# A mixture-of-experts layer with its two matmul layers a tile apart

**Profile.** One profiled execution on the slowest core, in us unless ns is written; L12 is line 12 of the kernel. 1 busy time (PEld: TensorE's weight loads), 2 busy tenths in 40 slices (PEclk: granted clock), 3 DMA queues, 4 the chain that ended last, 5 costly groups with the idle time before them and its releaser, 6 DMA issues.

```text
span 978.6 us, 19417 instructions
## 1 busy us (share of the span) xinstructions
PE 861.2 (88%) x5628; PEld 766.6 (78%) x5629; DVE 589.9 (60%) x1383; ACT 383.5 (39%) x895; POOL 454.3 (46%) x442
## 2 busy tenths in 40 slices
PE   5888979898850899999999998999999899899993
PEld 4777756666550789989988997998899899899893
DVE  5666866767550465665565566556556656656652
ACT  2423454545220334434443443444344344344341
POOL 1644456565663063463453336336333633633633
PEclk9989999999855799999999999999999999999997
DMA  8900213222225324323612522261253252252221
GB/s 351 375 5 19 88 67 122 77 109 89 95 94 122 121 44 111 71 42 49 140 34 44 136 44 42 49 140 33 44 139 50 34 138 44 38 132 46 44 49 21
DMA packets 53851, 85.39 MB, mean 87 GB/s; under 512 B 5312, under 2 KB 45376, under 8 KB 53056
## 3 DMA queue, kind: packets, MB, share of 16 engines
q1 hardware_dynamic: 32736, 56.85, 17.5%
q0 software_dynamic: 19584, 26.67, 16.4%
q10 hardware_dynamic: 1504, 1.56, 0.6%
HBM read 49.67 MB, written 35.38 MB: 87 GB/s over the span
## 4 chain that ended last, share of the span: by engine, by line
PE 57%; DVE 5%; issue 2%; DMA 1%; ACT 1%; DVEq 0%; SPq 0%; POOL 0%; POOLq 0%; ACTq 0%
PE bank L1236 26%; PE bank L1247 20%; PE bank L1249 10%; DVE y L1198 4%; PE bank L1217 2%; DVE hh L1177 1%; DVE hl L1182 1%; ACT y L1144 0%; DMA out<-y,meta_i 0%; DMA xe<-expert_lists 0%; DVEq L1023 0%; SPq L1002 0%; DVE xl L1162 0%; DVEq L1181 0%; ACT xh L1116 0%
## 5 line engine op out<-in xcount | busy, mean ns | idle before, releaser
L1247 PE MATMUL bank<-w2hl,hh 128*128 128x512 f32 x800 | 296.9, 410 | 19.8 <-DVE hl L1182 19.0
L1097 POOL DMA_INDIRECT out<-y,meta_i x104 | 173.1, 1664 | 258.8 <-DVE y L1198 235.3
L1236 PE MATMUL bank<-xh,w1h 128*128 128x256 f32 (+1 forms) x832 | 235.1, 283 | 4.1 <-issue 2.5
L1236 PE MATMUL bank<-xl,w1h 128*128 128x256 f32 (+1 forms) x832 | 235.7, 283 | 0.0
L1236 PE MATMUL bank<-xh,w1l 128*128 128x256 f32 (+1 forms) x832 | 234.6, 282 | 0.0
L1249 PE MATMUL bank<-w2hl,hl 128*128 128x256 f32 x800 | 228.4, 285 | 0.0
L1135 ACT ACTIVATE hid<-bank,b_s 128x256 f32<-128x256 f32 (+1 forms) x416 | 170.4, 464 | 139.5 <-PE bank L1236 132.4
L1247 PEld LDWEIGHTS bank<-w2hl,hh 128*128 128x128 f32 x800 | 155.4, 194 | 58.7 <-DVE hl L1182 25.5
L1236 PEld LDWEIGHTS bank<-xh,w1h 128*128 128x128 f32 x832 | 158.0, 190 | 7.7 <-issue 5.7
L1236 PEld LDWEIGHTS bank<-xh,w1l 128*128 128x128 f32 x832 | 158.2, 190 | 0.0
L1236 PEld LDWEIGHTS bank<-xl,w1h 128*128 128x128 f32 x832 | 157.4, 189 | 0.0
(11 more groups left out here) (152 smaller groups left out, 1138.1 us busy)
## 6 DMA issues: line engine op xcount, KB each, us to landing
xe<-expert_lists SPq DMA_DIRECT2D x53, 265.0 KB, 2.8
w1raw<-in_w SPq DMA_DIRECT2D x9, 1024.0 KB, 6.4
w2raw<-in_w SPq DMA_DIRECT2D x9, 1024.0 KB, 8.8
px<-in_xp SPq DMA_DIRECT2D x4, 1536.0 KB, 10.3
out<-h_all SPq DMA_DIRECT2D x12, 512.0 KB, 2.8
h_all<-in_txt SPq DMA_DIRECT2D x1, 4096.0 KB, 19.7
out<-y,meta_i POOLq DMA_INDIRECT x104, 3.8
h_all<-in_pos SPq DMA_DIRECT2D x1, 1536.0 KB, 18.8
```

What stands on the lines that cost most here:

```text
L1097: nc.gpsimd.indirect_dma_start(out=out, out_offset=bass.IndirectOffsetOnAxis(ap=meta_i[:, s:s + 1], axis=0), in_=y[:, s, :], in_offset=Non ...
L1236: last = nc.tensor.matmul(bank_s[c // 2][:, TILE * (c % 2):TILE * (c % 2) + n], w[:, d, P * c:P * c + P], x[:, d, 0:n], start=(d == 0 and ...
L1247: nc.tensor.matmul(bank_y[s][:], hh[:, c, P * s:P * s + P], w2hl[k][:, c, :], start=(c == 0), stop=False)
```

**Timings so far.**

| what | value |
|---|---|
| median of 3 runs | 977.46 us (976.06 to 985.07) |
| the profiled execution: its time, its span | 980.39 us, 978.6 us |
| TensorE busy | 861.2 us, 88% of the span |
| VectorE, ScalarE, GpSimd busy | 589.9, 383.5, 454.3 us |
| expert stage on TensorE: first transposes, end of the last matmul | 320.89 us, 963.55 us |
| TensorE waiting for `hl` at the second layer (L1247 for L1182) | 19.0 us in 8 waits, longest 2.4 us |
| granted clock of TensorE: mean, 360 to 362 us, 364 to 366 us | 0.94, 0.50, 1.00 |
| splits of weights by GpSimd in the expert stage (L106, L107) | 8 of each |

**Computes.**

```python
def ffn(x, W_gate, W1, b1, W2, b2):          # D = 256, H = 1024, E = 8, K = 2
    gate = jnp.einsum('bsd,de->bse', x, W_gate)
    kth = jax.lax.top_k(gate, K)[0][..., -1:]
    mask = jax.nn.softmax(jnp.where(gate >= kth, gate, -jnp.inf), axis=-1)
    h = jax.nn.relu(jnp.einsum('bsd,edh->bseh', x, W1) + b1)
    y = jnp.einsum('bseh,ehd->bsed', h, W2) + b2
    return (y * mask[..., None]).mean(axis=-2)

h = h + ffn(layernorm(h), W_gate, W1, b1, W2, b2)
```

**Change tried.** TensorE's order becomes: first layer of tile t+1, then second layer of tile t, also where t+1 belongs to the next expert. In the second layer the loop over the eight hidden chunks is outside and that over the two sub-tiles inside, so a chunk pair of `hh` and `hl` comes free as soon as both sub-tiles have used it (`pair_used`), and both sub-tiles end together. All eight rows of `b2` are loaded once. A further copy of the gate weights (`meta_m`) is kept between `meta_n` and `meta_w`. The weights of expert e+2 are cast and split behind the last tile of expert e; those of expert 1 at the start; none in the last two experts.

```diff
+        def each_expert(eng, first, second, behind_first, behind_all):
+            def expert(e, k, another, another_pair):
+                t0 = tile_of(eng, e)
+                t1 = tile_of(eng, e + 1, 1)
+                full = full_of(eng, e)
+                with eng.If(full > t0 + 1):
+                    with eng.Fori(t0 + 1, full) as t:
+                        first(t, e, k, SUB)
+                        second(t, e, k, SUB)
+                with eng.If(t1 > full):
+                    first(full, e, k, 1)
+                    second(full, e, k, SUB)
+                if another:
+                    first(t1, e + 1, 1 - k, SUB)
+                with eng.If(t1 > full):
+                    second(t1, e, k, 1)
+                with eng.If(full + 1 > t1):
+                    second(t1, e, k, SUB)
+                if another_pair:
+                    behind_all(e, k)
+            first(0, 0, 0, SUB)
+            behind_first()
+            pairs_of_experts(eng, expert)
...
         def _(sp):
+            load(0, 0)
+            weights(1, 0)
+            sp.dma_start(b2_s[:], b2.partition_broadcast(P)).then_inc(b2_in, 16)
...
         def _(pool):
+            split_next(1, 1)
+            def expert(e, k, another, another_pair):
+                t0 = tile_of(pool, e)
+                t1 = tile_of(pool, e + 1, 1)
+                with pool.Fori(t0, t1) as t:
+                    tile(t)
+                if another_pair:
+                    split_next(e + 2, k)
...
         def _(dve):
+            dve.wait_ge(b2_in, 16)
+            def first(t, e, k, subs):
                 n = P * subs
+                low_x(t + 2)
+                for q in range(HC // 2):
                     v = slice(2 * q, 2 * q + 2)
                     dve.wait_ge(hid_ready, HC * (t + 1) + 2 * q + 2)
+                    if q < HC // 2 - 1:
+                        dve.wait_ge(pair_used, (HC // 2 - 1) * t + q + 1)
+                    else:
+                        dve.wait_ge(y_done, SUB * t + SUB)
                     nc.vector.tensor_copy(hh[:, v, 0:n], hid[:, v, 0:n]).then_inc(hh_ready, 1)
...
+            def second(after, e, k, subs):
                 for s in range(subs):
                     w = meta_w[:, s, ds(1 + e, 1)]
+                    dve.wait_ge(y1_ready, SUB * after + s + 1)
                     nc.vector.scalar_tensor_tensor(y2[:, s, :], bank_y[s][:, 0:D], w, y1[:, s, :], ALU.mult,
                                                    ALU.add).then_inc(y2_ready, SUB // subs)
...
         def _(pe):
+            def second(after, e, k, subs):
+                for s in range(subs):
+                    pe.wait_ge(y2_ready, SUB * after + s + 1)
+                for c in range(HC):
+                    if c % 2 == 0:
+                        pe.wait_ge(hl_ready, HC // 2 * after + c // 2 + 1)
+                    for s in range(subs):
                         nc.tensor.matmul(bank_y[s][:], hh[:, c, P * s:P * s + P], w2hl[k][:, c, :],
                                          start=(c == 0), stop=False)
                         last = nc.tensor.matmul(bank_y[s][:, 0:D], hl[:, c, P * s:P * s + P], w2hl[k][:, c, 0:D],
                                                 start=False, stop=(c == HC - 1))
+                        if c == HC - 1:
+                            last.then_inc(y_done, SUB // subs)
+                    if c < HC - 1 and c % 2 == 1:
+                        last.then_inc(pair_used, 1)
```

More of the change, by code:

```diff
@@ L100, in build @@
         b1_s = sb("b1_s", [P, E * HC])
-        b2_s = sb("b2_s", [P, 2, D])
-        (w_raw, w_high, w_low, b1_in, b2_in) = sems(common, "w_raw", "w_high", "w_low", "b1_in", "b2_in")
+        (w_raw, w_high, w_low, b1_in) = sems(common, "w_raw", "w_high", "w_low", "b1_in")
         def split_low(eng, k):
@@ L110, in build @@
         attention(nc, sb, sems, ps, cst, ident, table, lists, out, out_steps, txt, xp, tok_wt, tok_b, pos,
-                  pack_a, pack_qk, pack_b, alphas, w1_v, w2_v, b1t, b2, consts, w1h, w1l, w2hl, w1raw, w2raw,
-                  b1_s, b2_s, w_raw, w_high, b1_in, b2_in, split_low)
+                  pack_a, pack_qk, pack_b, alphas, w1_v, w2_v, b1t, consts, w1h, w1l, w2hl, w1raw, w2raw,
+                  b1_s, w_raw, w_high, b1_in, split_low)
         experts(nc, sb, sems, ps, ident, table, lists, out, w1_v, w2_v, b2, w1h, w1l, w2hl,
-                w1raw, w2raw, b1_s, b2_s, w_raw, w_high, w_low, b1_in, b2_in, split_low)
+                w1raw, w2raw, b1_s, w_raw, w_high, w_low, b1_in, split_low)
 def attention(nc, sb_, sems, ps, cst, ident, table, lists, out, out_steps, txt, xp, tok_wt, tok_b, pos,
-              pack_a, pack_qk, pack_b, alphas, w1_v, w2_v, b1t, b2, consts, w1h, w1l, w2hl, w1raw, w2raw,
-              b1_s, b2_s, w_raw, w_high, b1_in, b2_in, split_low):
+              pack_a, pack_qk, pack_b, alphas, w1_v, w2_v, b1t, consts, w1h, w1l, w2hl, w1raw, w2raw,
+              b1_s, w_raw, w_high, b1_in, split_low):
     with ExitStack() as st:
@@ L255, in _ @@
             sp.dma_start(w2raw[:], w2_v[0]).then_inc(w_raw, 16)
-            sp.dma_start(b2_s[:, 0, :], b2[0].partition_broadcast(P)).then_inc(b2_in, 16)
             sp.dma_start(b1_s[:], b1t).then_inc(b1_in, 16)
@@ L966, in experts @@
 def experts(nc, sb_, sems, ps, ident, table, lists, out, w1_v, w2_v, b2, w1h, w1l, w2hl,
-            w1raw, w2raw, b1_s, b2_s, w_raw, w_high, w_low, b1_in, b2_in, split_low):
+            w1raw, w2raw, b1_s, w_raw, w_high, w_low, b1_in, split_low):
     with ExitStack() as st:
@@ L979, in experts @@
         hh, hl = sb("hh", [P, HC, TILE], F32R), sb("hl", [P, HC, TILE], F32R)
-        meta_n = sb("meta_n", [P, SUB, 1 + E])
-        meta_w = sb("meta_w", [P, SUB, 1 + E])
+        meta_n, meta_m, meta_w = (sb(name, [P, SUB, 1 + E]) for name in ("meta_n", "meta_m", "meta_w"))
         meta_i = sb("meta_i", [P, SUB], I32)
+        b2_s = sb("b2_s", [P, E, D])
         y1 = sb("y1", [P, SUB, D])
@@ L986, in experts @@
         bank_s, bank_y, bank_x = ps[0:4], ps[4:6], ps[6]
-        (xe_in, transposed, xh_ready, xl_ready, s1_done, hh_ready, hid_ready, hl_ready) = sems(
+        (xe_in, transposed, xh_ready, xl_ready, s1_done, hh_ready, hid_ready, hl_ready, pair_used, b2_in) = sems(
             st, "xe_in", "transposed", "xh_ready", "xl_ready", "s1_done", "hh_ready", "hid_ready",
-            "hl_ready")
-        (y_done, y1_ready, y2_ready, y_ready, y_free, meta_next, meta_ready, ids_ready) = sems(
-            st, "y_done", "y1_ready", "y2_ready", "y_ready", "y_free", "meta_next", "meta_ready", "ids_ready")
+            "hl_ready", "pair_used", "b2_in")
+        (y_done, y1_ready, y2_ready, y_ready, y_free, meta_next, meta_mid, meta_ready, ids_ready) = sems(
+            st, "y_done", "y1_ready", "y2_ready", "y_ready", "y_free", "meta_next", "meta_mid", "meta_ready",
+            "ids_ready")
         added = sems(st, "added0", "added1")
@@ L999, in experts @@
         MAX_TILES = E * (TOKENS // TILE) + E
[L1001 to L1009, removed]
-                for k in range(2):
[L1011 to L1029, removed]
@@ L1031, in following, with tile_of, full_of, pairs_of_experts @@
-        def following(i2):
-            return (i2 + 1) % E
+        def tile_of(eng, e, least=0):
+            return eng.value_load(table[0:1, ds(TB_TILE + e, 1)], min_val=least, max_val=MAX_TILES)
+        def full_of(eng, e):
+            return eng.value_load(table[0:1, ds(TB_FULL + e, 1)], min_val=1, max_val=MAX_TILES)
+        def pairs_of_experts(eng, body):
+            with eng.Fori(0, E // 2 - 1) as i:
+                for k in range(2):
+                    body(2 * i + k, k, True, True)
+            for k in range(2):
+                body(E - 2 + k, k, k == 0, False)
@@ L1035, in _, with load, weights @@
         @block.sync
         def _(sp):
-            def weights_of_next(e, k, t0):
-                sp.wait_ge(w_low, 2 * e + 2)
-                n = following(e)
+            def load(t, row):
+                sp.wait_ge(transposed, t + 1)
+                sp.wait_ge(meta_next, t + 1)
+                sp.dma_start(xe[:], lists[ds(row, TILE), :].rearrange("(s p) c -> p s c", p=P)
+                             ).then_inc(xe_in, 16)
+            def weights(n, e1):
+                sp.wait_ge(w_low, 2 * e1 + 2)
@@ L1040, in weights_of_next @@
                 sp.dma_start(w1raw[:], w1_v[ds(n, 1)].squeeze(0)).then_inc(w_raw, 16)
                 sp.dma_start(w2raw[:], w2_v[ds(n, 1)].squeeze(0)).then_inc(w_raw, 16)
[L1043 to L1056, removed]
@@ L1058, in _ @@
-            each_expert(sp, tile, behind_first=weights_of_next, behind_all=bias_of_next)
+            load(0, 0)
+            weights(1, 0)
+            sp.dma_start(b2_s[:], b2.partition_broadcast(P)).then_inc(b2_in, 16)
+            def expert(e, k, another, another_pair):
+                t0 = tile_of(sp, e)
+                t1 = tile_of(sp, e + 1, 1)
+                with sp.If(t1 > t0 + 1):
```

(120 more changed lines are left out.)

**Forecast.** TensorE was taken to bound the expert stage. Six boundaries at about 32 us against 31 us for seven before, an even start and some 5 us at the end summed to about 983 us, range 955 to 995.

**Effect.** New time over old: 1.0098, so slower.

| | before | after |
|---|---|---|
| median of 10 runs each | 981.36 us (976.06 to 985.24) | 988.92 us (985.83 to 994.41) |
| ratio, 95% interval | 1 | 1.0098 (1.0077 to 1.0119) |
| the profiled execution: time, span | 980.39, 978.6 us | 991.29, 989.5 us |
| TensorE busy; mean granted clock | 861.2 us; 0.940 | 861.4 us; 0.937 |
| first to last matmul of the expert stage | 320.89 to 963.55 = 642.7 us | 322.33 to 974.34 = 652.0 us |

What follows compares the result with a forecast made beforehand.

Steps and rivals of the forecast that it cites:

- No gain inside an expert: Inside an expert: TensorE's undisturbed tile takes 11.76 us with no gap between layers, so running layers a tile apart gains nothing.
- The boundaries: Expert boundaries: GpSimd's split holds VectorE 9.3 us; 5 us each, six cost about 32 us against 31 us for seven before.
- The room for `y2`: At a boundary: TensorE runs about 4 us ahead of y2, which the next second layer needs.
- The start: Start of the expert stage: one of the seven splits falls there, and the start comes out even.
- The end: Last tile: overlap is lost, both sub-tiles end together and wait for y2 and the gate weights, some 5 us.
- The sum: Whole kernel: the terms together give about 983 us, range 955 to 995.
- within 1%: Whole kernel: time within 1% of the kernel before, chance 0.42.
- slower by over 1%: Whole kernel: time over 1% longer than the kernel before, chance 0.30.
- The way it might have been faster: VectorE's blocked work falls where TensorE doesn't need it: boundaries' 31 us go, 951 us; faster by over 1%: 0.28.

**Why the prediction held.**

**No gain inside an expert.** The argument was that TensorE's tile has no gap between its layers, so that setting them a tile apart saves nothing there. That held: a full tile takes 11.76 us before and after, and TensorE is busy for 861.2 and 861.4 us.

**The boundaries.** Before, GpSimd's split of the next expert's weights held VectorE's `y`, made `hl` late and cost each of eight boundaries 4.4 us. The prediction said that in the new order the split would start behind the last tile's scatter, in the middle of the next tile's second layer, hold VectorE ahead of `y2`, and cost TensorE 3 to 4 us of waiting and some low clock, 5 us at each of six boundaries (about 32 us, as it added them). The mechanism is what the trace shows, but for the moment: the split begins in the last 1.5 us of that second layer or as it ends, not in its middle. That it is the main cause of the outcome is shown by runs beside the kernel before: with the six splits cut to 8 columns in the new order, which makes them 0.2 to 0.3 us instructions and the later experts' low parts stale, the kernel took 950.1 us, 0.9706 of before, where the change as it stands took 1.0098 of before (988.92 us); and with the same splits done whole by VectorE it took 951.62 us, 0.9742 of before. So the main cause is this: what the change was able to win at the boundaries, it lost there again, 37.5 us over six boundaries for 35.2 us over eight.

This is also the term that was mis-sized: a boundary costs 6.3 us in the mean, not 5, because the wait is 4.2 to 4.5 us. The room for `y2` was about right: the prediction had some 4 us, and with the splits cut short `y2` is done 3.7 us before TensorE needs it. What was longer than reckoned is the delay: the split began late, with one to two hidden pairs and `y2` still to do, and two operations of those pairs were held to the end of one split instruction each.

**The start.** The prediction set its six boundaries against seven of the eight before and said that the start, where each kernel has one more split, comes out even. So counted it nearly did: before, the start lies 6.5 us over the steady tiles, 4.4 us of it behind the first split; after, 5.7 us. But what costs there is not the split. TensorE now goes from the first tile's first layer to the second's, and waits 2.17 us for `xl`, which isn't cast yet; before, it had the first tile's second layer to do meanwhile. With the low clock around it the start without its split is 3.7 us longer (5.7 us against 2.0 us). So the term came out near even by luck, as the prediction gave no reason for it. The trace shows why the split costs nothing: GpSimd starts it at 340.52 us, before TensorE starts its second layer at 343.08 us, so VectorE is held early and still has both `y2` done in time.

```profile
340.52 4.61 POOL L105 TENSOR_TENSOR w1l<-w1raw,w1h 128x2048 fp32r<-128x2048 f32 x1 [5.65 <-DVE w1h L1247]
345.10 4.86 POOL L106 TENSOR_TENSOR w2hl<-w2raw,w2hl 128x2048 fp32r<-128x2048 f32 x1
345.52 4.98 DVE L1224 TENSOR_TENSOR hl<-hid,hh 128x512 fp32r<-128x512 f32 x1
353.62 0.87 DVE L1233 SCALAR_TENSOR_TENSOR y<-bank,meta_w,y 128x256 f32<-128x256 f32 x2
```

TensorE's next second layer starts at 354.83 us, without a wait, and its first layers are 11.76 us apart from 348.72 us on.

**The end.** Foreseen as 5 us: the last second layer waits 2.22 us for `y2`, then runs at a low clock (pairs of matmuls 0.64 us apart instead of 0.35 us); 4.0 us in all.

**The sum.** In the prediction's terms: boundaries +6.7 us (37.5 us against 30.8 us for seven) where it had +1, start -0.8 where it had 0, end +4.0 where it had +5, and about -0.5 around half tiles; together 9.4 us, by which TensorE's expert stage grew. The small terms, each a little better than foreseen, hid 2.3 of the 5.7 us by which the boundaries were set too low. The forecast of 983 us stands 6 us above the 977.46 us that it started from; measured were 988.92 us, 7.6 us above the 981.36 us of the kernel before in the same comparison, so 3.9 us of the miss lie in the starting value. The ratio of 1.0098 (1.0077 to 1.0119) is at the border between "within 1%", which had the largest chance, and "slower by over 1%".

**The way it might have been faster.** The prediction gave the case in which VectorE's held work falls where TensorE doesn't need it 951 us. With the splits on VectorE, behind `y` and ahead of the next tile's `xl`, the case is real: 951.62 us. It isn't the order that was measured, since GpSimd reaches its split only after the scatter. Nor is the order itself the source of that gain: with the splits cut to 8 columns, the old order took 944.05 us and the new one 950.1 us, which puts the price of the new order, without any hold, at about 6 us of start and end; by their traces the expert stage was 612.3 us in the new order and 604.9 us in the old, 7.4 us apart.

**What holds and what does not.** `y2`, which takes one of its inputs from PSUM, is never long: 484 ns at most after the change, though none runs beside a split there. In the kernel before, at each of the eight boundaries a `y2` ran in the middle of a split instruction at its usual length of 0.48 or 0.49 us; at the first, GpSimd's instruction runs from 347.20 to 351.81 us:

```profile
349.96 0.48 DVE L1192 SCALAR_TENSOR_TENSOR y<-bank,meta_w,y 128x256 f32<-128x256 f32 x1 [2.29 <-ACT y L1144]
```

`hh` and `hl`, which have their inputs in SBUF, reach 4.75 and 5.12 us after the change. The Trainium skill, in "SBUF — State Buffer", section "SBUF: two separate sides", says that VectorE and GpSimd share a pair of ports as an exclusive lock, which goes for a whole instruction to whichever starts first: an operation of VectorE in a 2-port mode or with two SBUF inputs (this one only against a GpSimd operation that reads SBUF), or one of GpSimd. This case's traces agree, with a subtraction of 4.89 us that takes 0.69 us otherwise and a cast of 4.66 us that takes 0.43 us otherwise.

**What to carry over.**

Before reordering TensorE's work, list what ends its present waits: here they came from a GpSimd instruction that held VectorE, and a longer lead on TensorE only moved the wait from `hl` to `y2`. A large elementwise operation on GpSimd can hold VectorE's operations that read SBUF alone until it ends (here 4.6 to 5.0 us each time), so look at what VectorE still owes at the moment at which GpSimd reaches it, and compare with doing the work on VectorE. A software pipeline also has two ends: a stage that used to cover a wait there no longer does.

**What was not expected of the hardware.**

- The split takes VectorE 2.29 us an instruction and GpSimd 4.6 to 5.0 us; so the holder took twice the time that the held engine would have needed for the same work. The Trainium skill, "GPSIMD Engine Reference", section "Engine selection", gives GpSimd as about twice as slow for elementwise operations with two inputs; the two measured lengths agree.
- Between two split instructions that follow each other on GpSimd without a gap, VectorE gets just one held operation through (it ends at 421.59 us, the next at 426.52 us), so two instructions in a row hold nearly as long as their sum.
- The time lost at the low clock does not go by the length of the wait before it. Behind the wait of 2.22 us at the end of the stage, matmuls take 0.63 us that take 0.39 us at the full clock, and 1.6 us are lost; behind the 2.42 us of before it is 2.0 us; behind the waits of 4.2 to 4.5 us it is 1.6 to 1.8 us at five boundaries and 3.0 us at one.
